# An attention and MLP kernel on one core: the MLP's second layer with two quarters of the tokens in turns, and the first block's first four tiles activated behind the last exponential

## The chip, the cores and the metric

The kernel runs on one core of one Trainium2 chip. The metric is device time in microseconds of one execution. A core has TensorE (PE, with its own weight loads PEld), VectorE (DVE), ScalarE (ACT), GpSimd (POOL) and SyncE (SP), which here issues the transfers. Each engine works through its own list of instructions in order; between engines there are semaphores: an instruction adds to one when it is done, and another engine waits until it has reached a number.

## The reference

There are 64 sequences of 64 tokens with 256 features, 4096 tokens in all. A first small cross attention (stage z here) is followed by two cross-attention layers with 16 heads of 128 and one extra bias key, and then by an MLP. The change lies in the MLP and where it begins:

```python
        res = x
        h = _layer_norm(x, ln2_scale, ln2_offset)
        x = res + _cross_attention(h, xf_2, wq2, bq2, wk2, bk2, wv2, bv2, wo2, bo2, bias_k2, bias_v2)
        h = _layer_norm(x, ln_mlp_scale, ln_mlp_offset)
        h = jax.nn.gelu(h @ w_fc1 + b_fc1, approximate=False) @ w_fc2 + b_fc2
        return x + h
```

`w_fc1` is 256 x 1024 and `w_fc2` is 1024 x 256.

## The kernel before

The tokens are worked in 8 blocks of 512 (`BLOCKS`, `TOK`), four groups of 128 each, which are called quarters here. Every float32 product is made of three matmuls: each operand is split into a high part that the matmul format holds and a low rest, and hi x hi, hi x lo and lo x hi are added in PSUM.

**The attention part** is 128 super-slots (`LAST`), 8 for each of the 16 pairs of layer and block. In slot U, PE issues the logits (L1181), the values of the slot before (L1197), the projections that `projections(U)` lists, each into one of two PSUM banks `ps_pr` in turns (`PLAN`; a use of a bank waits until the use two before it has been read out), and the output product of the slot before (L1213). VectorE takes the maximum and subtracts (L917, L921), ScalarE takes the exponential (L703), and VectorE sums, normalises (L932, both operands in SBUF) and transposes. Then VectorE makes the low part of the context (L911). ScalarE reads the banks out in `evac`.

**The MLP.** The 1024 hidden features are 8 tiles of 128 (`FT`). For each tile the first layer is 6 matmuls of 512 columns (`m_fc1`, printed under L1078); ScalarE applies Gelu with the bias (L643) into one of four slots of `g_raw` and copies the high part to `g_hi` (L647); VectorE subtracts for the low part `g_lo` (`gelu_low`, L862). A slot of `g_raw` is free for tile j when the `g_lo` of tile j - 4 is made. The second layer (`m_fc2`, L1258) has for each quarter p 8 tiles times 3 matmuls of 256 columns, 24 for a quarter and 96 for a block. Quarters 0 and 1 lie in the bank `ps_o[0]`, 2 and 3 in `ps_o[1]`. When a bank is complete VectorE adds it to `x_st` (L997); when both are, SP stores `x_st` and loads the next residual into it, and GpSimd adds the second layer's bias to it (L557, both operands in SBUF). SP also takes the normalised input of the block after next through DRAM, in order to turn it (L397, L401), and ScalarE and VectorE split it (L724, L727, L983).

**Where the MLP begins.** The first block's tiles (uses `("F", j)`) are already projected in the last two slots: tiles 0 and 1 in slot LAST - 2, tiles 2 to 5 in slot LAST - 1, then the transposes `("B", 15)` (L1121), the output product of slot LAST - 2, the last values, tiles 6 and 7, the last output product and `finish` (L1223). VectorE's `x_out` (L901) then empties `ps_o`, and the second layer of block 0 waits for it. ScalarE's order in slot LAST - 1 is context copy, Gelu of tile 2, exponential, Gelu of tiles 3, 4, 5, the copies of B, and a split of a weight piece (`split_high`, L604), which GpSimd's `split_low` (L518, both operands in SBUF) follows. Gelu and Exp are in different tables of ScalarE; a load of a table is put into the list wherever the function changes.

Of the kernel before, what the change touches and what calls it, by code (L numbers as in the profile page):

```python
# [57 lines left out]

BIAS_ROWS = {0: 1, 2: 2, 4: 3, 61: 4, 63: 5, 65: 6, 67: 7}
PARAMETERS = {59: 1, 123: 2}

# [43 lines left out]


Z_SPLITS = {10: ("q", 0), 14: ("k", 0), 18: ("v", 0), 22: ("q", 1)}


def stage_of(U):
# [22 lines left out]
def build(nc, x, ctx, ctx_t, zw, zb, weights, rows, bo, b2, out):  # L135
# [112 lines left out]
    q_mm k_mm v_mm q_ev k_ev v_ev x_raw_ev x_hi_ev x_ev c_hi_ok c_ok bias_col half_done qk_done max_done sub_done exp_done sum_done rec_done norm_done  # L248
    turned pt_ld0 pt_ld1 pv_done cxhi_done cxlo_done o_done pbt_done pbt_hi pbt_ev pbt_copied fin_done xout_done
    m_bld m_xld m_rld m_sto m_st m_mv m_eps m_rs m_xn m_xt m_xt_st m_xt_ld m_xraw m_xhi m_xlo  # L250
    m_fc1 m_gelu m_ghi m_glo m_fc2 m_res m_out""".split()
    S = type("Semaphores", (), {n: nc.alloc_semaphore(n) for n in names})
    z_ld = [S.z_ld0, S.z_ld1, S.z_ld2, S.z_ld3]
    pt_ld = [S.pt_ld0, S.pt_ld1]
# [15 lines left out]
    def evac_of(use):  # L270

        kind, idx = use
        return {"Q": S.q_ev, "K": S.k_ev, "V": S.v_ev, "W": S.w_ev, "R": S.prm_ok, "B": S.pbt_ev, "F": S.m_gelu}[kind], idx + 1

    def ge(engine, sem, value):
        if value > 0:
# [2 lines left out]
    with nc.Block() as block:  # L279
# [287 lines left out]
        def _(e):  # L567
# [44 lines left out]
            def evac(use):  # L612
                kind, idx = use
                bank = PLAN[use][0]
                layer, head = idx // (BLOCKS * H), idx % H
                if kind == "Q":
                    e.wait_ge(S.q_mm, idx + 1)
                    if idx == 0:
                        e.wait_ge(S.z_vmm, ZPAIRS)
                    e.activation(q_sb[:, place(idx), :], ps_pr[bank][:], ACT.Identity,  # L620
                                 bias=parameter(0, layer)[:, head:head + 1]).then_inc(S.q_ev, 1)
                elif kind == "K":
                    e.wait_ge(S.k_mm, idx + 1)
                    e.activation(k_sb[:, idx % HG, :, 0:Q], ps_pr[bank][:].rearrange("p (a c) -> p a c", c=Q),  # L624
                                 ACT.Identity, bias=parameter(1, layer)[:, head:head + 1]).then_inc(S.k_ev, 1)
                elif kind == "V":
                    e.wait_ge(S.v_mm, idx + 1)
                    e.activation(v_sb[:, idx % PAIRS, :], ps_pr[bank][:], ACT.Copy).then_inc(S.v_ev, 1)  # L628
                elif kind == "B":
                    e.wait_ge(S.pbt_done, idx + 1)  # L630
                    ge(e, S.fin_done, idx)
                    e.activation(pbt_sb[0:H + 1, :], ps_pr[bank][0:H + 1, :], ACT.Copy).then_inc(S.pbt_hi, 1)
                    e.wait_ge(S.pbt_hi, idx + 1)
                    e.activation(pbt_sb[64:64 + H + 1, :], pbt_sb[0:H + 1, :].bitcast(F32), ACT.Copy).then_inc(S.pbt_copied, 1)
                elif kind == "F":
                    gelu(0, idx, bank)

            def gelu(b, j, bank):
                n = b * FT + j
                e.wait_ge(S.m_fc1, n + 1)  # L640
                e.wait_ge(S.prm_ok, LAYERS + 1)
                ge(e, S.m_glo, n - 3)
                e.activation(g_raw[:, j % 4, :], ps_pr[bank][:], ACT.Gelu, bias=prm[:, LAYERS % 2, j:j + 1]).then_inc(S.m_gelu, 1)  # L643
                e.wait_ge(S.m_gelu, n + 1)
                if b > 0 and j == 0:
                    e.wait_ge(S.m_fc2, b * 2)
                e.activation(g_hi[:, j, :], g_raw[:, j % 4, :], ACT.Copy).then_inc(S.m_ghi, 1)  # L647
# [46 lines left out]
            def super_slot(U):  # L694
                g, u = U // STEPS, U % STEPS
                uses = projections(U)
                if U >= 1:
                    context_high_of(U - 1, 0)
                    context_high_of(U - 1, 1)

                evac(uses[0])
                e.wait_ge(S.sub_done, U + 1)
                e.activation(s_sb[:], s_sb[:], ACT.Exp, scale=SCALE).then_inc(S.exp_done, 1)  # L703
                for use in uses[1:]:
                    if use != ("F", 6) and use != ("F", 7):
                        evac(use)
                if u == 5:
                    x_high(g + 1)
                if u == 6 and g + 1 < ALL:
                    context_high(g + 1)  # L710
                for n, group in SPLITS.get(U, []):
                    split_high(n, group, stage_of(U))

            for U in range(LAST):
                super_slot(U)
            for b in range(2):
                context_high_of(LAST - 1, b)
            for j in (FT - 2, FT - 1):
                evac(("F", j))

# [15 lines left out]
        def _(e):  # L736
# [90 lines left out]
            def evac(use):  # L827
                kind, idx = use
                bank = PLAN[use][0] if use in PLAN else None
                if kind == "R":  # L830
                    e.wait_ge(S.r_mm, idx + 1)
                    e.tensor_copy(prm[:, idx % 2, :], (ps_pr[bank][:, 0:PRM] if idx else ps_o[1][:, 256:256 + PRM])).then_inc(S.prm_ok, 1)
                    if idx < LAYERS:
                        e.wait_ge(S.consts_ok, 6)
                        e.wait_ge(S.prm_ok, idx + 1)
                        e.tensor_tensor(lmat[:].rearrange("p h c -> p (h c)")[:, 0:H * (H + 1):H + 2],
                                        parameter(3, idx), parameter(4, idx), ALU.subtract)
                        e.tensor_copy(lmat[:, :, H], parameter(4, idx)).then_inc(S.lmat_ok, 1)
                elif kind == "B":
                    e.wait_ge(S.pbt_hi, idx + 1)  # L840
                    e.tensor_tensor(pbt_sb[32:32 + H + 1, :], ps_pr[bank][0:H + 1, :], pbt_sb[0:H + 1, :].bitcast(F32), ALU.subtract).then_inc(S.pbt_ev, 1)
                elif kind == "F":
                    gelu_low(0, idx)
                elif kind == "W":
                    layer, group = idx // GROUPS, idx % GROUPS
                    e.wait_ge(S.w_mm, idx + 1)
                    if group == 0:
                        e.wait_ge(S.bo_ld, layer * 16 + 16)
                    else:
                        e.wait_ge(S.w_ev, idx)  # L850
                    e.tensor_tensor(bw_f[:], ps_pr[bank][0:H + 1, 0:D], bw_f[:], ALU.add).then_inc(S.w_ev, 1)
                    if group == GROUPS - 1:
                        e.wait_ge(S.w_ev, idx + 1)
                        ge(e, S.fin_done, layer * BLOCKS)
                        e.tensor_copy(bw_sb[0:H + 1, :], bw_f[:]).then_inc(S.bw_hi, 1)
                        e.tensor_copy(bw_sb[32:32 + H + 1, :], bw_f[:])
                        e.wait_ge(S.bw_hi, layer + 1)
                        e.tensor_tensor(bw_sb[64:64 + H + 1, :], bw_f[:], bw_sb[0:H + 1, :].bitcast(F32), ALU.subtract).then_inc(S.bw_ok, 1)

            def gelu_low(b, j):  # L860
                e.wait_ge(S.m_ghi, b * FT + (j + 1))
                e.tensor_tensor(g_lo[:, j, :], g_raw[:, j % 4, :], g_hi[:, j, :].bitcast(F32), ALU.subtract).then_inc(S.m_glo, 1)  # L862

            for i in range(2):
# [48 lines left out]
            def super_slot(U):  # L913
# [25 lines left out]
                if u == 1 and g > 0:  # L939
                    x_out(g - 1)  # L940
                for use in projections(U):
                    if use != ("F", 6) and use != ("F", 7):
                        evac(use)
                if u == 2:
                    ln_stats(g + 1)
# [27 lines left out]

            for U in range(LAST):
                super_slot(U)
            context_low_of(LAST - 1)
            for j in (FT - 2, FT - 1):
                evac(("F", j))
            x_out(ALL - 1)

            def m_xlo(b):
# [21 lines left out]
        def _(e):  # L1003
# [246 lines left out]
            output(LAST - 1)  # L1250
            finish(ALL - 1)

            def m_fc2(b, p, tiles):
                t = slice(P * p, P * p + P)
                for j in tiles:
                    w2 = [w["q"][:, 2 + j // HG, D * (j % HG):D * (j % HG) + D] for w in (w_hi, w_lo)]
                    for n, (g, w) in enumerate(((g_hi, w2[0]), (g_hi, w2[1]), (g_lo, w2[0]))):
                        ins = e.matmul(ps_o[p // 2][:, D * (p % 2):D * (p % 2) + D], g[:, j, t], w,  # L1258
                                       start=(j == 0 and n == 0), stop=(j == FT - 1 and n == 2))
                if p % 2 and tiles[-1] == FT - 1:  # L1260
                    ins.then_inc(S.m_fc2, 1)

            e.wait_ge(S.wq_ok, (LAYERS + 1) * GROUPS)
            for b in range(BLOCKS):
# [6 lines left out]
                    e.wait_ge(S.xout_done, ALL)  # L1271
                else:
                    e.wait_ge(S.m_out, b * 2)
                e.wait_ge(S.m_glo, b * FT + (FT - 2))
                m_fc2(b, 0, range(FT - 2))
                for j in (FT - 2, FT - 1):
                    e.wait_ge(S.m_glo, b * FT + (j + 1))
                    m_fc2(b, 0, range(j, j + 1))
                for p in range(1, PAIRS):
                    m_fc2(b, p, range(FT))  # L1280


# [35 lines left out]
```

## Time and profile before

| | us |
|---|---|
| median of 3 runs | 2127.78 |
| lowest and highest | 2125.7, 2128.72 |
| the profiled execution | 2129.63 |
| its span, first to last instruction | 2127.8 |
| PE busy in the span | 2072.2 (97%) |
| DVE, ACT, POOL busy | 1080.2, 1055.3, 312.9 |

Times inside the profile are microseconds from the span's start. Busy time of PE counts matmuls, whose ends are modelled: one of 256 columns is drawn 0.28 us long though the next starts earlier, so pace is read from start to start. The mean granted clock of PE is 0.997 of full speed over the span; 1.00 is 2.4 GHz and 0.50 is 1.2 GHz.

### The profile page before, as it was taken

The numbers are of one execution on the slowest core, as the hardware profiler recorded it, in microseconds if no ns is written. First come the engines' busy times: TensorE is split into PE (matmuls) and PEld (weight loads), VectorE is DVE, ScalarE is ACT, GpSimd is POOL, SyncE is SP. The second block draws the span as 40 slices with busy tenths as digits, with TensorE's granted clock in tenths as the row PEclk, the third lists the DMA queues.
The fourth block names the chain that finished last, engine by engine and source line by source line (L and its number), as shares of the span: only waits on it lengthen the run. The fifth ranks groups of instructions, "written<-read, shape, count | busy, mean of one in ns | idle before, by whom it ended". The sixth has DMA issues, their size and how long they took to land.

```text
span 2127.8 us, 61793 instructions
## 1 busy us (share of the span) xinstructions
PE 2072.2 (97%) x27467; PEld 1791.8 (84%) x27467; DVE 1080.2 (51%) x2062; ACT 1055.3 (50%) x1859; POOL 312.9 (15%) x307
## 2 busy tenths in 40 slices
PE   7888999999999999999999999999999999999999
PEld 5666888888888888888888888888888888888888
DVE  5785445454545454544445444445454545465563
ACT  5776554445454544444544444444444444445544
POOL 6893310000000000001320000000000000011110
PEclk9999999999999999999999999999999999999999
DMA  4521111111121211113421111111111111223432
GB/s 150 168 84 62 22 41 41 42 39 44 35 48 32 44 39 41 40 42 101 120 61 41 41 41 41 41 41 42 40 41 41 42 41 41 62 60 89 119 100 70
DMA packets 308467, 123.97 MB, mean 58 GB/s; under 512 B 243788, under 2 KB 293354, under 8 KB 308202
## 3 DMA queue, kind: packets, MB, share of 16 engines
q1 hardware_dynamic: 308202, 120.02, 21.5%
q8 instruction: 217, 3.56, 0.7%
q14 instruction: 48, 0.39, 0.1%
HBM read 73.83 MB, written 29.36 MB: 48 GB/s over the span
## 4 chain that ended last, share of the span: by engine, by line
PE 92%; POOL 3%; ACT 2%; DVE 2%; issue 1%; DMA 0%; SPq 0%; ACTq 0%; POOLq 0%; DVEq 0%
PE ps_pr L1078 54%; PE ps_o L1213 17%; PE ps_l L1181 7%; PE ps_c L1197 6%; PE ps_o L1258 4%; PE ps_l L1037 1%; ACT z_p L573 1%; DVE g_lo L862 1%; PE ps_o L1070 1%; POOL z_xn L495 1%; PE ps_pr L1128 1%; DVE z_nmx L760 1%; ACT z_pt L581 1%; POOL z_sn L496 1%; POOL z_rs L491 0%
## 5 line engine op out<-in xcount | busy, mean ns | idle before, releaser
L917 DVE TENSOR_REDUCE small<-ps_l 128x8 f32<-128x520 f32 x128 | 89.6, 700 | 573.6 <-PE ps_l L1181 573.6
L692 ACT ACTIVATE cx_hi<-ps_c 128x512 fp32r<-128x512 f32 x254 | 137.9, 595 | 406.2 <-PE ps_c L1197 376.1
L1213 PE MATMUL ps_o<-w_hi_o,cx_hi 128*128 128x256 f32 x1016 | 290.7, 286 | 0.0
L1213 PE MATMUL ps_o<-w_lo_o,cx_hi 128*128 128x256 f32 x1016 | 287.6, 283 | 0.0
L1213 PE MATMUL ps_o<-w_hi_o,cx_lo 128*128 128x256 f32 x1016 | 287.3, 283 | 0.0
L624 ACT ACTIVATE k_sb<-ps_pr,prm 128x512 f32<-128x512 f32 x256 | 176.7, 690 | 174.2 <-PE ps_pr L1078 174.2
L1078 PE MATMUL ps_pr<-h_hi,w_hi_q 128*128 128x512 f32 x640 | 257.4, 402 | 3.6 <-ACT g_raw L643 2.7
L620 ACT ACTIVATE q_sb<-ps_pr,prm 128x512 f32<-128x512 f32 x256 | 176.6, 690 | 161.6 <-PE ps_pr L1078 158.5
L1078 PE MATMUL ps_pr<-h_lo,w_hi_q 128*128 128x512 f32 x640 | 249.7, 390 | 0.4 <-issue 0.4
L1078 PE MATMUL ps_pr<-h_hi,w_lo_q 128*128 128x512 f32 x640 | 249.9, 390 | 0.0
L628 ACT ACTIVATE v_sb<-ps_pr 128x512 f32<-128x512 f32 x256 | 153.3, 599 | 175.0 <-PE ps_pr L1078 175.0
L1078 PE MATMUL ps_pr<-w_hi_v,c_hi 128*128 128x512 f32 x512 | 207.0, 404 | 0.0
L1213 PEld LDWEIGHTS ps_o<-w_hi_o,cx_hi 128*128 128x128 f32 x1016 | 194.8, 192 | 11.7 <-DVE x_st L901 5.7
L1078 PE MATMUL ps_pr<-w_hi_v,c_lo 128*128 128x512 f32 x512 | 199.8, 390 | 0.0
L1078 PE MATMUL ps_pr<-c_hi,w_hi_k 128*128 128x512 f32 x512 | 199.5, 390 | 0.0
L1078 PE MATMUL ps_pr<-w_lo_v,c_hi 128*128 128x512 f32 x512 | 199.5, 390 | 0.0
L1078 PE MATMUL ps_pr<-c_hi,w_lo_k 128*128 128x512 f32 x512 | 199.2, 389 | 0.0
L1078 PE MATMUL ps_pr<-c_lo,w_hi_k 128*128 128x512 f32 x512 | 199.2, 389 | 0.0
L1213 PEld LDWEIGHTS ps_o<-w_lo_o,cx_hi 128*128 128x128 f32 x1016 | 194.8, 192 | 3.5
L1213 PEld LDWEIGHTS ps_o<-w_hi_o,cx_lo 128*128 128x128 f32 x1016 | 194.6, 192 | 0.0
L924 DVE TENSOR_REDUCE small<-s_sb 128x8 f32<-128x520 f32 x128 | 89.0, 695 | 172.5 <-ACT s_sb L703 172.5
L1181 PE MATMUL ps_l<-k_sb,q_sb 64*64 64x65 f32 x8192 | 172.2, 221 | 1.3 <-issue 1.2
(155 smaller groups left out, 3827.7 us busy)
## 6 DMA issues: line engine op xcount, KB each, us to landing
x_st<-x_scratch SPq DMA_DIRECT2D x41, 512.0 KB, 3.8
pt_sb<-s_sb SPq DMA_DIRECT2D x512, 32.0 KB, 2.0
x_turned<-x_st SPq DMA_DIRECT2D x68, 128.0 KB
x_t<-x_turned SPq DMA_DIRECT2D x17, 512.0 KB, 3.8
ct_st<-ctx_t SPq DMA_DIRECT2D x16, 512.0 KB, 4.0
x_scratch<-x_st SPq DMA_DIRECT2D x16, 512.0 KB, 3.0
w_raw_q<-weights SPq DMA_DIRECT2D x12, 512.0 KB, 4.8
z_x<-x SPq DMA_DIRECT2D x32, 128.0 KB, 2.2
```

The lines of the kernel that those rows point to most:

```text
L495: e.tensor_scalar(z_xn[:], z_x[:, i % ZX, :], z_mv[:, par, 0, 0:1], z_rs[:, par, 0:1], ALU.subtract, ALU.mult).then_inc(S.z_norm_x, 1)
L620: e.activation(q_sb[:, place(idx), :], ps_pr[bank][:], ACT.Identity, bias=parameter(0, layer)[:, head:head + 1]).then_inc(S.q_ev, 1)
L624: e.activation(k_sb[:, idx % HG, :, 0:Q], ps_pr[bank][:].rearrange("p (a c) -> p a c", c=Q), ACT.Identity, bias=parameter(1, layer)[:, hea ...
L628: e.activation(v_sb[:, idx % PAIRS, :], ps_pr[bank][:], ACT.Copy).then_inc(S.v_ev, 1)
L692: e.activation(by_batch(context(U)[0], b), ps_c[b][:].rearrange("p (s q) -> p s q", q=Q), ACT.Copy).then_inc(S.cxhi_done, 1)
L917: e.reduce_max(four(mx), logits, AX.X).then_inc(S.max_done, 1)
L924: e.reduce_sum(sm, s_sb[:], AX.X).then_inc(S.sum_done, 1)
L1078: ins = e.matmul(dst, a, b, start=(n == 0), stop=(n == len(terms) - 1))
L1181: ins = e.matmul(ps_l[64 * b:64 * b + 64, i, KEYS * j:KEYS * j + KEYS], q_sb[rows, place(HG * n + j), t:t + Q], k_sb[rows, j, 2 * (p0 + i) ...
L1197: ins = e.matmul(ps_c[b][64 * c:64 * c + 64, o:o + Q], v_sb[r, p0 + i, k:k + 64], pt_sb[r, HG * i + hh, :], start=True, stop=True, skip_gr ...
L1213: ins = e.matmul(ps_o[ph][:, D * i:D * i + D], a[:, i, P * hh:P * hh + P], b[:, hg, D * hh:D * hh + D], start=(hg == 0 and i == 0 and hh = ...
L1258: ins = e.matmul(ps_o[p // 2][:, D * (p % 2):D * (p % 2) + D], g[:, j, t], w, start=(j == 0 and n == 0), stop=(j == FT - 1 and n == 2))
```

## The change

Two things are done.

In the second layer, quarters 0 and 1 are worked in turns: both take their first four tiles, then both the next two, then both the seventh, then both the eighth, each step with a wait for the low part of its last tile. Quarters 2 and 3 follow whole. The flag that starts an accumulation in a bank is now given once a bank.

In the first block, tiles 0 to 3 are copied raw, with the bias, out of their banks into the four slots of `g_raw` (Identity), tiles 0 and 1 in slot LAST - 2, tiles 2 and 3 behind the last exponential. Their Gelu is taken later, in place, from SBUF. The order of the Gelus is `FIRST_TILES` = 0, 1, 4, 5, 2, 3, 6, 7; tiles 4 to 7 are activated out of their banks as before. On ScalarE the order from the last slot is: context copy, exponential, split_high, raw copies of 2 and 3, Gelu and high part of 0, 1, 4, 5, the copies of B, the last context copy, Gelu and high part of 2, 3, 6, 7. VectorE makes the low parts of the first block after the last slot's transposes, and `x_out` behind all eight.

```diff
+RAW = 4
+FIRST_TILES = (0, 1, 4, 5, 2, 3, 6, 7)
...
+def tiles(b):
+    return FIRST_TILES if b == 0 else tuple(range(FT))
...
+        if kind == "F":
+            return (S.m_raw, idx + 1) if idx < RAW else (S.m_gelu, tiles(0).index(idx) + 1)
...
                 elif kind == "F":
-                    gelu(0, idx, bank)
+                    if idx < RAW:
+                        e.wait_ge(S.m_fc1, idx + 1)
+                        e.wait_ge(S.prm_ok, LAYERS + 1)
+                        e.activation(g_raw[:, idx, :], ps_pr[bank][:], ACT.Identity, bias=prm[:, LAYERS % 2, idx:idx + 1]).then_inc(S.m_raw, 1)
+                    else:
+                        gelu(0, idx, bank)
 
             def gelu(b, j, bank):
-                n = b * FT + j
-                e.wait_ge(S.m_fc1, n + 1)
-                e.wait_ge(S.prm_ok, LAYERS + 1)
-                ge(e, S.m_glo, n - 3)
-                e.activation(g_raw[:, j % 4, :], ps_pr[bank][:], ACT.Gelu, bias=prm[:, LAYERS % 2, j:j + 1]).then_inc(S.m_gelu, 1)
+                n = b * FT + tiles(b).index(j)
+                if b == 0 and j < RAW:
+                    e.wait_ge(S.m_raw, j + 1)
+                    e.activation(g_raw[:, j % 4, :], g_raw[:, j % 4, :], ACT.Gelu).then_inc(S.m_gelu, 1)
+                else:
+                    e.wait_ge(S.m_fc1, b * FT + j + 1)
+                    ge(e, S.m_glo, n - 3 if b > 0 else tiles(0).index(j - 4) + 1)
+                    e.activation(g_raw[:, j % 4, :], ps_pr[bank][:], ACT.Gelu, bias=prm[:, LAYERS % 2, j:j + 1]).then_inc(S.m_gelu, 1)
...
-                evac(uses[0])
+                if U < LAST - 1:
+                    evac(uses[0])
                 e.wait_ge(S.sub_done, U + 1)
                 e.activation(s_sb[:], s_sb[:], ACT.Exp, scale=SCALE).then_inc(S.exp_done, 1)
-                for use in uses[1:]:
-                    if use != ("F", 6) and use != ("F", 7):
+                if U < LAST - 1:
+                    for use in uses[1:]:
                         evac(use)
...
             for U in range(LAST):
                 super_slot(U)
+            for j in range(2, RAW):
+                evac(("F", j))
+            for j in (0, 1):
+                gelu(0, j, None)
+            for j in (4, 5):
+                evac(("F", j))
+            evac(("B", ALL - 1))
             for b in range(2):
                 context_high_of(LAST - 1, b)
+            for j in (2, 3):
+                gelu(0, j, None)
             for j in (FT - 2, FT - 1):
                 evac(("F", j))
...
             for U in range(LAST):
                 super_slot(U)
+            for j in tiles(0)[0:4]:
+                gelu_low(0, j)
+            evac(("B", ALL - 1))
             context_low_of(LAST - 1)
-            for j in (FT - 2, FT - 1):
-                evac(("F", j))
+            for j in tiles(0)[4:]:
+                gelu_low(0, j)
             x_out(ALL - 1)
...
                         ins = e.matmul(ps_o[p // 2][:, D * (p % 2):D * (p % 2) + D], g[:, j, t], w,
-                                       start=(j == 0 and n == 0), stop=(j == FT - 1 and n == 2))
+                                       start=(p % 2 == 0 and j == 0 and n == 0), stop=(j == FT - 1 and n == 2), skip_group_check=True)
...
-                e.wait_ge(S.m_glo, b * FT + (FT - 2))
-                m_fc2(b, 0, range(FT - 2))
-                for j in (FT - 2, FT - 1):
-                    e.wait_ge(S.m_glo, b * FT + (j + 1))
-                    m_fc2(b, 0, range(j, j + 1))
-                for p in range(1, PAIRS):
+                for first, end in ((0, 4), (4, 6), (6, 7), (7, 8)):
+                    e.wait_ge(S.m_glo, b * FT + end)
+                    for p in range(2):
+                        m_fc2(b, p, tiles(b)[first:end])
+                for p in range(2, PAIRS):
                     m_fc2(b, p, range(FT))
```

## Rows read from the trace of the kernel before

**Rows 1.** The page's chain that ended last, by engine.
```profile
PE 92%; POOL 3%; ACT 2%; DVE 2%; issue 1%; DMA 0%; SPq 0%; ACTq 0%; POOLq 0%; DVEq 0%
```

**Rows 2.** The chain in order of time (start, us, what), the MLP.
```profile
1947.54 11.75 PE ps_o L1258 x96
1959.29 10.92 PE ps_pr L1078 x48
...
2124.61 0.02 issue
```

**Rows 3.** PE's instructions, blocks 1 and 4 (start, us, what, [idle before <-releaser]).
```profile
1959.13 0.40 PE L1078 MATMUL ps_pr<-h_hi,w_hi_q 128*128 128x512 f32 x1
...
1970.03 0.28 PE L1258 MATMUL ps_o<-w_hi_q,g_hi 128*128 128x256 f32 x1
...
1972.43 0.28 PE L1258 MATMUL ps_o<-w_hi_q,g_lo 128*128 128x256 f32 x1
1974.08 0.39 PE L1258 MATMUL ps_o<-w_hi_q,g_hi 128*128 128x256 f32 x1 [1.38 <-DVE g_lo L862]
...
2043.12 0.36 PE L1258 MATMUL ps_o<-w_hi_q,g_hi 128*128 128x256 f32 x1 [1.59 <-DVE g_lo L862]
```

**Rows 4.** Groups of PE, 1959.13 to 2124.7 (busy, mean ns | idle before).
```profile
L1258 PE MATMUL ps_o<-w_hi_q,g_hi 128*128 128x256 f32 x224 | 63.9, 285 | 6.7 <-DVE g_lo L862 6.7
```

**Rows 5.** Instructions of VectorE and GpSimd at the end of block 1's first layer.
```profile
1970.26 0.69 DVE L862 TENSOR_TENSOR g_lo<-g_raw,g_hi 128x512 fp32r<-128x512 f32 x1 [0.67 <-ACT g_hi L647]
...
1971.10 2.38 POOL L557 TENSOR_TENSOR x_st<-x_st,b_bc 128x1024 f32<-128x1024 f32 x1 [13.38 <-DMA x_st<-x_scratch]
...
1971.62 2.41 DVE L862 TENSOR_TENSOR g_lo<-g_raw,g_hi 128x512 fp32r<-128x512 f32 x1 [0.67 <-ACT g_hi L647]
```

**Rows 6.** ScalarE's instructions in and behind the last slot.
```profile
1928.21 1.28 ACT L703 ACT_TABLE_LOAD   x1
1929.51 0.64 ACT L703 ACTIVATE s_sb<-s_sb 128x520 f32<-128x520 f32 x1
1930.16 1.28 ACT L643 ACT_TABLE_LOAD   x1
...
1936.96 1.06 ACT L604 ACTIVATE w_hi_q<-w_raw_q 128x1024 fp32r<-128x1024 f32 x1
1939.88 1.09 ACT L692 ACTIVATE last_hi<-ps_c 128x512 fp32r<-128x512 f32 x2 [1.86 <-PE ps_c L1197]
...
1943.52 0.63 ACT L647 ACTIVATE g_hi<-g_raw 128x512 fp32r<-128x512 f32 x1
```

**Rows 7.** PE's instructions in and behind the last slot.
```profile
1932.20 0.50 PE L1078 MATMUL ps_pr<-h_hi,w_hi_q 128*128 128x512 f32 x1 [2.67 <-ACT g_raw L643]
...
1934.21 1.06 PE L1121 MATMUL ps_pr<-ident,pb_sb 128*17 128x128 f32 x4
...
1938.65 1.16 PE L1197 MATMUL ps_c<-pt_sb,v_sb 64*64 64x64 f32 x64
```

**Rows 8.** A group of the page, whole span (busy, mean ns | idle before).
```profile
L620 ACT ACTIVATE q_sb<-ps_pr,prm 128x512 f32<-128x512 f32 x256 | 176.6, 690 | 161.6 <-PE ps_pr L1078 158.5
```

**Rows 9.** VectorE's instructions in and behind the last slot.
```profile
1926.02 0.70 DVE L921 TENSOR_TENSOR s_sb<-ps_l,small 128x520 f32<-128x520 f32 x1
...
1931.23 0.68 DVE L932 TENSOR_TENSOR s_sb<-s_sb,small 128x512 f32<-128x512 f32 x1
...
1946.15 1.29 DVE L901 TENSOR_TENSOR x_st<-ps_o,x_st 128x512 f32<-128x512 f32 x2 [1.27 <-PE ps_o L1223]
```

**Rows 10.** Stretches: us, busy of PE, PEld, DVE, ACT, POOL, granted clock, DMA share, GB/s.
```profile
1932.90:1936.40 3.50, 3.50 (x16) 2.81 (x15) 3.50 (x7) 3.00 (x6) 0.00 (x0) 0.52 0.17 28
...
1959.10:2124.70 165.60, 158.78 (x1010) 143.24 (x1008) 88.84 (x144) 89.01 (x130) 23.81 (x17) 1.00 0.35 98
```

**Rows 11.** VectorE's normalise and GpSimd's weight split in an earlier slot.
```profile
1062.44 2.95 DVE L932 TENSOR_TENSOR s_sb<-s_sb,small 128x512 f32<-128x512 f32 x1
...
1062.43 2.41 POOL L518 TENSOR_TENSOR w_lo_o<-w_raw_o,w_hi_o 128x1024 fp32r<-128x1024 f32 x1
```

More of the change, by code:

```diff
@@ L250, in build @@
     m_bld m_xld m_rld m_sto m_st m_mv m_eps m_rs m_xn m_xt m_xt_st m_xt_ld m_xraw m_xhi m_xlo
-    m_fc1 m_gelu m_ghi m_glo m_fc2 m_res m_out""".split()
+    m_fc1 m_raw m_gelu m_ghi m_glo m_fc2 m_res m_out""".split()
     S = type("Semaphores", (), {n: nc.alloc_semaphore(n) for n in names})
@@ L272, in evac_of @@
         kind, idx = use
-        return {"Q": S.q_ev, "K": S.k_ev, "V": S.v_ev, "W": S.w_ev, "R": S.prm_ok, "B": S.pbt_ev, "F": S.m_gelu}[kind], idx + 1
+        if kind == "F":
+            return (S.m_raw, idx + 1) if idx < RAW else (S.m_gelu, tiles(0).index(idx) + 1)
+        return {"Q": S.q_ev, "K": S.k_ev, "V": S.v_ev, "W": S.w_ev, "R": S.prm_ok, "B": S.pbt_ev}[kind], idx + 1
     def ge(engine, sem, value):
@@ L841, in evac @@
                     e.tensor_tensor(pbt_sb[32:32 + H + 1, :], ps_pr[bank][0:H + 1, :], pbt_sb[0:H + 1, :].bitcast(F32), ALU.subtract).then_inc(S.pbt_ev, 1)
-                elif kind == "F":
-                    gelu_low(0, idx)
                 elif kind == "W":
@@ L860, in gelu_low @@
             def gelu_low(b, j):
-                e.wait_ge(S.m_ghi, b * FT + (j + 1))
+                e.wait_ge(S.m_ghi, b * FT + (tiles(b).index(j) + 1))
                 e.tensor_tensor(g_lo[:, j, :], g_raw[:, j % 4, :], g_hi[:, j, :].bitcast(F32), ALU.subtract).then_inc(S.m_glo, 1)
@@ L941, in super_slot @@
                 for use in projections(U):
-                    if use != ("F", 6) and use != ("F", 7):
+                    if use[0] != "F" and use != ("B", ALL - 1):
                         evac(use)
@@ L1251, in _, with m_fc2 @@
             finish(ALL - 1)
-            def m_fc2(b, p, tiles):
+            def m_fc2(b, p, part):
                 t = slice(P * p, P * p + P)
-                for j in tiles:
+                for j in part:
                     w2 = [w["q"][:, 2 + j // HG, D * (j % HG):D * (j % HG) + D] for w in (w_hi, w_lo)]
@@ L1258, in m_fc2 @@
                         ins = e.matmul(ps_o[p // 2][:, D * (p % 2):D * (p % 2) + D], g[:, j, t], w,
-                                       start=(j == 0 and n == 0), stop=(j == FT - 1 and n == 2))
-                if p % 2 and tiles[-1] == FT - 1:
+                                       start=(p % 2 == 0 and j == 0 and n == 0), stop=(j == FT - 1 and n == 2), skip_group_check=True)
+                if p % 2 and part[-1] == FT - 1:
                     ins.then_inc(S.m_fc2, 1)
```

## The prediction

> **What bounds the kernel now.** I read the page's chain of work first. TensorE (PE) is 92% of it [rows 1], so only time in which PE stands still, or work that PE must wait for, can move the end. The change touches the last softmax slot and the MLP behind it; I read the chain from there on [rows 2]. From the first MLP block's second layer (1947.54) to the end it is second-layer runs of 96 matmuls (11.75 us) and first-layer runs of 48 (10.92 us for block 1). The reader is to see how little else there is: seven blocks, 1 to 7, lie between 1959.29 and 2124.61, 165.32 us.
>
> Then PE's own instructions in blocks 1 to 7 [rows 3]. Block 1's second layer begins at 1970.03; 18 matmuls of quarter 0 (tiles 0 to 5) and three for tile 6 are issued by 1972.43, that is 20 steps in 2.40 us, 0.12 us each. The next starts at 1974.08, after 1.38 us idle, released by VectorE's g_lo: the wait for tile 7. In block 4 the idle time, 1.59 us, comes directly at the start, for tile 5. Over the seven blocks VectorE's g_lo is the releaser of 6.7 us of idle time of the second layer [rows 4], about one such stretch in each.
>
> Why is g_lo late? In block 1 GpSimd's residual add runs from 1971.10 to 1973.48, and the g_lo of tile 7 that starts at 1971.62 takes 2.41 us against 0.69 for the one before it [rows 5]. An operation of VectorE with two operands in SBUF that starts inside one of GpSimd's finishes after it.
>
> **Part one: two quarters in turns.** Removed: the order in which quarter 0 must go through tiles 6 and 7 before quarter 1 begins. Added: nothing; the same 96 matmuls with their weight loads, in the same banks. Bank 0 (quarters 0 and 1) still completes at the 48th matmul and bank 1 at the 96th, so the two output adds and their transfers keep their places relative to the matmuls.
>
> Where does PE need each tile now, counted from the second layer's start T? Tiles 0 to 3 at T; 4 and 5 after 24 matmuls, T + 2.88; 6 after 36, T + 4.32; 7 after 42, T + 5.04. Block 1's T is 1970.03 and its stretched tile 7 ends at 1974.03, T + 4.00: 1.04 us of cover. Block 4's tile 5 ends just before 2043.12, and its T is that minus 1.59, so T + 1.5 against 2.88. An undisturbed tile 7 costs one Gelu (0.69), one copy (0.63) and one g_lo (0.69), some 2.2 us behind its matmuls. So I cost every one of the seven waits at nothing; if the cover were gone, the old price would return.
>
> What is won is the block's length over 48 + 96 matmuls without a pause. Block 1's first layer is from 1959.13 to 1970.03 [rows 3], 10.90 us; 96 steps of 0.12 are 11.52. Seven times 22.42 is 156.94, against 165.32: **8.4 us**. It is more than the 6.7 us idle because each wait also lets the pipe drain and start again. If a switch between quarters cost the few hundredths that are seen at a first matmul, it would be 7.9 (11.59 in place of 11.52).
>
> What is late next? GpSimd's add hangs on the previous block's output store and SP's queue, which stands behind VectorE's transposes late in the second layer, and these follow ScalarE and GpSimd, not PE's pause. The next block now begins 1.2 us sooner, so the add falls some 1.2 us later in it, on tile 6 or 7 rather than on 5 or 6. That is block 1's case, with its 1.04 us of cover. The next block's h_lo follows this block's last g_lo on VectorE and has the rest of the second layer, over 7 us, as cover.
>
> **Part two: the first block.** Before, ScalarE loads the Exp table (1928.21), runs Exp (1929.51), loads the Gelu table (1930.16, 1.28 us) [rows 6]; PE stands still for 2.67 us until tile 3 leaves its bank (1932.20), and the transposes B start at 1934.21 [rows 7]. Now tiles 0 and 1 leave raw, with Identity: 0.69 us, the price of the q copies of the same form [rows 8]. Two table loads of 1.28 go, and one remains. The added work is four raw copies of 0.69; the Gelus of tiles 0 to 3 then run from SBUF, for which I take Exp's 0.64. Step by step:
>
> - max and subtract end at 1926.72 [rows 9], Exp runs to 1927.4, 2.75 us earlier than before. split_high of q's last piece (1.06) now stands ahead of tiles 2 and 3, to 1928.45; raw copies to 1929.15 and 1929.85. PE's pace in the first layer is 10.90 us over 48, 0.227 each; the old idle began at 1929.53 behind tile 4, so tile 3 is done at about 1927.9, and PE then waits 1.3 us for the first raw copy.
> - PE issues tiles 4 and 5 by 1931.9. The bank of B belongs to tile 4, and tile 4 is now third in the Gelu order: load to 1931.15, tiles 0 and 1 (four operations of about 0.64) to 1933.7, Gelu of 4 to 1934.4. So B starts at 1934.4, **0.2 us later** than before, after some 2.4 us idle. Behind ScalarE's queue at this point are tile 5, B's copies and the last context copy; all are done before values ends.
> - From B to the start of the last values it was 4.44 us (1934.21 to 1938.65); I keep that.
> - Behind values ScalarE has the context copy (1.09) and then four tiles, 2, 3, 6, 7, instead of two that it did while waiting for PE: four times 1.3 with hand-overs, then g_lo 0.69, then x_out, which now stands behind the last g_lo, 1.29 [rows 9]. From the context copy's start that is 8.2 to 8.5 us; before it was 1947.54 - 1939.88 = 7.66. **+0.6 us**; finish on PE decided before (x_out at 1946.15, 6.3 us after the context copy's start); now the last g_lo ends some 7 us after it and decides.
>
> The two unknowns. (a) The clock: after the 2.67 us idle the granted clock was 0.52 from 1932.9 to 1936.4 [rows 10], nearly all of it at 1.2 GHz instead of 2.4, that is some 1.6 us lost, of which 1.05 behind B (28 steps of 0.12 would be 3.4, and 4.44 were taken). The idles of 1.38 to 1.59 in the MLP cost no clock: 1.00 from 1959.1 on, 2.4 GHz. The new idles, 1.3 and 2.4, lie between: -1.0 if the clock holds, +0.6 if the whole loss falls behind B; I take no change, as 2.4 is nearer to 2.67. (b) The collision: GpSimd's split of q's last piece now starts when ScalarE's split ends, 1.06 us behind Exp and give or take 0.1; VectorE's normalise (L932, 1931.23) starts 1.08 us behind Exp's end (1930.15) [rows 6, 9]. When the two started 0.01 us apart, L932 took 2.95 us instead of 0.68 [rows 11]. That would end VectorE's slot 2.3 us later and with it the g_lo of tile 0, which the Gelu of tile 4 must await (g_raw slot 0): B 1.0 us later. It is nearly a toss-up; I take no collision and keep +1.0 as a bound.
>
> One rule is weighed here. The trace has a table load at 1.28 us with the next activation 0.02 us behind it [rows 6]. The Trainium skill (ScalarE: Activation LUTs, What ACT_TABLE_LOAD costs) puts 1.38 us of drain on top, 2.66 us a switch; by it the load ahead of tile 0 would push B by another 1.4 and the sum would be 6.2 rather than 7.6 gained.
>
> **The sum.** 8.4 - 0.2 - 0.6 = **7.6 us** off. Profiled execution: span 2127.8 to 2120.2, its time 2129.63 to 2122.0. That execution lies 1.85 us above the median of the runs, 2127.78, so the median should come to **2120.2**.
>
> **The rivals.**
> 1. The first block costs more: collision and full clock loss, +1.0 + 0.6, and the slow end of the tail, +0.2. Gain 5.8, time 2122.0. For it: start times within 0.1 us, and two idles instead of one. Against: the clock loss can as well fall away. 0.25.
> 2. The first block gains: the clock holds. Gain 8.6, time 2119.2. For it: two idles, each shorter than the 2.67, with 2.7 us of work between. 0.15.
> 3. Half of the waits come back: the add falls so late that tile 7 is ready after T + 5.04 in three or four blocks. It needs an add that starts after T + 2.5; block 1 shows T + 1.07, the other blocks, whose stretch ends before tile 6 or at tile 5, earlier ones, and the shift of 1.2 us brings them no further than block 1. Gain 4, time 2124; inside 0.2%. 0.06.
> 4. Slower: turning between quarters hurts PE. Two quarters with four pieces each make 8 pieces where there were two, and every piece begins behind a wait. If PE paused at each and the clock fell to half in one second layer after another, each block would lose up to 11.5 us; one such block turns the sum, and 1.1 of them (12 us) make it slower by over 0.2%. Against: the first layer changes bank every 6 matmuls at full clock [rows 10], and the old order changed quarter without any pause. The Trainium skill (TensorE: Matmul & The Clock Gate, A second HAM failure mode: psum-queue depth-cycling) tells of a kernel in which cycling through banks did this; by it the time would be 2130 or more. 0.04.
>
> **How the numbers follow.** Forecast 0.50, rivals 0.25, 0.15, 0.06, 0.04. What a measurement of this kernel can tell from no change is about 0.2%, 4.3 us: under 2123.5 is faster. Forecast and rivals 1 and 2 lie below it; with the runs' own spread of 1.5 us about the median rival 1 leaks over a little. Faster 0.87, same 0.09, slower 0.04. The range goes from rival 2 with the spread (2117.7) to the threshold's far side, 2123.8, which takes in rival 1 with the spread.
>
> **What would show it.** Right: no idle of PE in the second layer of blocks 1 to 7, block period 22.4 us; one table load, after tile 3's raw copy; Exp ending at about 1927.4; PE idle about 1.3 ahead of tile 4 and 2.4 ahead of B; the MLP's first matmul at about 1948.3; g_lo still stretched where the add runs. Wrong: any g_lo wait of PE beyond block 0, L932 at 2.9 us in the last slot, a second-layer run of 96 above 11.8 us, or a clock below 1.00 in the MLP.

## The result: 5.4 us faster, and the first block costs more than forecast

| | before | changed |
|---|---|---|
| median of 15 runs, us | 2128.46 | 2123.08 |
| lowest and highest, us | 2125.7, 2129.66 | 2121.46, 2125.0 |
| profiled execution, its span, us | 2129.63, 2127.8 | 2123.65, 2121.9 |

The ratio is 0.9976, with a 95% interval of 0.9968 to 0.9984: 3.4 to 6.8 us faster. The time forecast was 2120.2, the range 2117.7 to 2123.8. The median lies in the range and 0.4 us under the 2123.5 that the prediction took as its bound for faster. The direction was right and the gain smaller than the 7.6 us forecast; the term that missed most lies in the second part, and it was the one that I had called a toss-up and put at nothing.

The changed kernel's chain of work in order of time (start, us, what), from the last slot's values to the end; the lines for [rows 2]:

```profile
1924.33 0.93 PE ps_c L1226 x64
1925.27 0.51 PE ps_l L1210 x32
1925.78 0.02 issue
...
1927.27 0.65 ACT s_sb L722
...
1928.99 2.90 DVE s_sb L958
...
1934.39 0.60 DVE g_lo L888
...
1935.08 0.70 ACT g_raw L661
1935.77 0.04 issue
1935.82 0.77 PE ps_pr L1150 x4
1936.58 4.22 PE ps_o L1242 x24
1940.80 1.09 PE ps_c L1226 x64
...
1949.92 11.75 PE ps_o L1288 x96
1961.67 10.91 PE ps_pr L1107 x48
1972.58 11.51 PE ps_o L1288 x96
1984.09 10.91 PE ps_pr L1107 x48
...
2118.62 0.02 issue
```

From 1961.67 on the reader is to see PE alone: 48 and 96 matmuls in turns, 10.91 and 11.51 us. Seven blocks end at 2118.62: 156.95 us where there were 165.32, that is **8.37 us less**. The same group of PE's instructions as in [rows 4], now 1961.5 to 2118.7, has no idle time:

```profile
L1288 PE MATMUL ps_o<-w_hi_q,g_hi 128*128 128x256 f32 x224 | 63.4, 283 | 0.0
```

The tail of the first block is the other half. PE's instructions that begin behind idle time, from 1917 to the end (all of them; compare [rows 3, 7]):

```profile
1929.48 0.50 PE L1107 MATMUL ps_pr<-h_hi,w_hi_q 128*128 128x512 f32 x1 [0.80 <-ACT g_raw L649]
1935.82 0.77 PE L1150 MATMUL ps_pr<-ident,pb_sb 128*17 128x128 f32 x4 [3.28 <-ACT g_raw L661]
1949.92 0.36 PE L1288 MATMUL ps_o<-w_hi_q,g_hi 128*128 128x256 f32 x1 [1.73 <-issue]
```

The transposes B wait 3.28 us, not 2.4. VectorE and GpSimd at that time show why (compare [rows 11]):

```profile
1928.91 0.17 DVE L957 TENSOR_TENSOR pb_sb<-s_sb,small 128x8 f32<-128x8 f32 x1
1928.99 2.88 DVE L958 TENSOR_TENSOR s_sb<-s_sb,small 128x512 f32<-128x512 f32 x1
...
1928.93 2.40 POOL L528 TENSOR_TENSOR w_lo_q<-w_raw_q,w_hi_q 128x1024 fp32r<-128x1024 f32 x1 [14.65 <-ACT w_hi_q L614]
```

GpSimd's weight split started 0.06 us ahead of VectorE's normalise, which took 2.88 us instead of 0.68. VectorE's later work moved with it, among it the g_lo of tile 0, whose slot of `g_raw` the Gelu of tile 4 needs; and B's bank is free only when that Gelu has read it. ScalarE stood still for it:

```profile
1935.08 0.69 ACT L661 ACTIVATE g_raw<-ps_pr,prm 128x512 f32<-128x512 f32 x1 [1.28 <-DVE g_lo L888]
```

And the granted clock fell behind B this time (the columns of [rows 10]):

```profile
1936.40:1939.90 3.50, 3.50 (x19) 3.50 (x19) 2.06 (x3) 2.34 (x5) 0.00 (x0) 0.55 0.62 197
```

**The account.** I measure the tail from the end of the last logits to the second layer's first matmul. Before it ran from 1925.22 to 1947.54, 22.32 us; now from 1925.78 to 1949.92, 24.14 us: **1.82 longer**. B starts 10.04 us into the tail instead of 8.99 (+1.05); B to values, which start at 1940.73 in PE's own rows, takes 4.91 instead of 4.44 (+0.47); values to the second layer takes 9.19 instead of 8.89 (+0.30). The stretch ahead of the tail, which the change doesn't touch, was 0.56 longer in this execution. -8.37 + 1.82 + 0.56 = -5.99 us, which is the difference of the spans within their rounding.

### The profile page after: what moved, and what is told of

Same layout as the page of the kernel before. It is cut to its first block, busy times and chain, and to the rows that moved or that the text cites. A ratio compares the mean times of both kernels' runs of the same rounds, so it can differ in the third digit from the quotient of the medians.

```text
span 2121.9 us, 61795 instructions
## 1 busy us (share of the span) xinstructions
PE 2071.9 (98%) x27467; PEld 1793.8 (85%) x27467; DVE 1083.2 (51%) x2062; ACT 1054.4 (50%) x1861; POOL 312.3 (15%) x307
## 4 chain that ended last, share of the span: by engine, by line
PE 93%; POOL 3%; ACT 2%; DVE 1%; issue 1%; DMA 0%; SPq 0%; ACTq 0%; POOLq 0%; DVEq 0%
PE ps_pr L1107 55%; PE ps_o L1242 18%; PE ps_l L1210 7%; PE ps_c L1226 6%; PE ps_o L1288 4%; PE ps_l L1066 1%; ACT z_p L583 1%; PE ps_o L1099 1%; POOL z_xn L505 1%; PE ps_pr L1157 1%; DVE z_nmx L788 1%; POOL z_sn L506 1%; ACT z_pt L591 1%; POOL z_rs L501 0%; PE ps_o L1252 0%
```

## The experiments

Each is compared with runs of the kernel before on the same chip. A chip's series has its own medians; those of before were 2128.23 us for part one alone, part two alone, the split put back and B behind the output product, and 2128.6 us for the other four. Two things keep medians and single profiles from being compared closely. The stretch ahead of the tail, where no edit changes PE's list, ended between 1922.33 and 1925.78 us in the ten profiled executions, latest in the changed kernel's, and no run here shows what sets it. And the granted clock falls in some executions and not in others. So the terms of the tail are compared where both profiles have no fall in it: part two alone, 22.64 us, is the yardstick for what is done to the changed kernel.

### Part one alone

```diff
-                e.wait_ge(S.m_glo, b * FT + (FT - 2))
-                m_fc2(b, 0, range(FT - 2))
-                for j in (FT - 2, FT - 1):
-                    e.wait_ge(S.m_glo, b * FT + (j + 1))
-                    m_fc2(b, 0, range(j, j + 1))
-                for p in range(1, PAIRS):
+                for first, end in ((0, 4), (4, 6), (6, 7), (7, 8)):
+                    e.wait_ge(S.m_glo, b * FT + end)
+                    for p in range(2):
+                        m_fc2(b, p, range(first, end))
+                for p in range(2, PAIRS):
                     m_fc2(b, p, range(FT))
```

> The kernel before with part one alone (quarters 0 and 1 in turns), the first block as before. My theory (part one is worth 8.4 us, part two costs some 1.8): no wait of PE for g_lo in blocks 1 to 7, seven blocks in 156.9 us, time 8.4 us under before, ratio 0.9961, and faster than the changed kernel by about 2 to 3 us. Rival (the two parts each give about half of the 5.4 us): ratio 0.9987, slower than the changed kernel.

Measured: 2119.39 us (2118.72 to 2119.64), ratio 0.9957 (0.9945 to 0.997). No wait for g_lo is left; the second layer of block 7 ends at 2113.70, 156.95 us behind block 1's start at 1956.75. The tail is 21.20 us instead of 22.32: the clock did not fall in it in this execution, and the wait of 2.67 us ahead of tile 5 is there as before. So part one is worth all of the gain and more, and a fall of the clock makes about 1.1 us of difference between two executions of the same tail. The time is 3.7 us under the changed kernel's, more than the 2 to 3 expected.

### Part two alone

The changed kernel with the old order of the quarters and its waits.

> The changed kernel with the old order of the second layer, so part two alone. My theory: the g_lo waits are back in blocks 1 to 7 (6.7 us idle, 8.4 us in all), and the first block's tail is 1.8 us longer than before (B later by 1.0, half-clock stretch behind B 0.5, x_out chain 0.2); ratio 1.0009, with 1.0 us more or less by the clock. Rival (the first block's part gains too): ratio below 0.9995.

Measured: 2130.82 us (2126.98 to 2132.49), ratio 1.0009 (1.0001 to 1.0018). 5.6 us of idle time for g_lo are back in the blocks, and the seven blocks take 164.55 us, 7.6 more than in the changed kernel where I had expected 8.4. The tail is 22.64 us without a fall of the clock in it; against the first experiment's 21.20, the same condition, part two costs 1.44 us. The rival is out: the second part loses. Put beside the changed kernel's 24.14, a fall of the clock behind B costs 1.5. The profiled execution, 2127.95 us, is one of three at 2127.0 to 2128.2; the other eight lie at 2130.2 to 2132.5, and no profile shows what they lost.

### ScalarE's split of q's last piece put back behind the copies of B

```diff
+                if U < LAST - 1:
-                for n, group in SPLITS.get(U, []):
-                    split_high(n, group, stage_of(U))
+                    for n, group in SPLITS.get(U, []):
+                        split_high(n, group, stage_of(U))
...
             evac(("B", ALL - 1))
+            split_high("q", 3, LAYERS)
             for b in range(2):
                 context_high_of(LAST - 1, b)
```

> The changed kernel with ScalarE's split of q's last piece put back behind the copies of B. My theory (the collision of GpSimd's split with L958, the normalise, holds VectorE for 2.2 us and with it the Gelu of tile 4): the normalise takes 0.68 us, raw copies of tiles 2 and 3 come 1.06 us earlier, PE idle ahead of B falls from 3.3 to about 1.3 to 2.3, B starts 1.9 us earlier, time 1.9 to 2.5 us under the changed kernel. Rival (tile 4 is late because ScalarE has the table load and four operations ahead of it, whatever VectorE does): B earlier by the 1.06 us of the split alone, and time 1.0 us under the changed kernel; third, the clock decides and nothing is seen in time.

Measured: 2119.61 us (2119.55 to 2119.76), ratio 0.9959 (0.9946 to 0.9971). The normalise is back at 0.69 and B waits 2.28 us; the two lines are VectorE's and PE's:

```profile
1926.98 0.69 DVE L960 TENSOR_TENSOR s_sb<-s_sb,small 128x512 f32<-128x512 f32 x1
...
1931.82 0.61 PE L1152 MATMUL ps_pr<-ident,pb_sb 128*17 128x128 f32 x4 [2.28 <-ACT g_raw L661]
```

B starts 8.10 us into the tail instead of 10.04, 1.94 earlier, as my theory had it and not 1.06. The tail is 20.70 us. In this execution the clock fell in block 0's second layer instead, which took 13.23 us rather than 11.75. By the medians the gain on the changed kernel is some 3.5 us, more than expected. Between the two profiled executions it is 4.0: 3.44 in the tail and 2.06 in the stretch ahead of it, which the edit doesn't touch, less 1.48 for the fall in block 0. How the 3.5 of the medians divide over the edit, the clock and that stretch stays open; 1.94 is what the tail shows without a fall (22.64 to 20.70).

### GpSimd's low split made to wait, ScalarE's order untouched

```diff
+                if U == LAST - 1:
+                    e.wait_ge(S.turned, LAST)
                 for n, group in SPLITS.get(U, []):
                     split_low(n, group, stage_of(U))
```

> The changed kernel with GpSimd's low split of q's last piece made to wait until VectorE's last transposes are done; ScalarE's order is untouched. This parts the collision from the order of ScalarE. My theory: normalise 0.68 us, the Gelu of tile 4 follows ScalarE's own queue, B 0.9 to 1.0 us earlier than in the changed kernel's frame (PE idle ahead of B 3.3 to 2.4), time 1 us under the changed kernel, up to 2.5 if the clock holds as well. Rival (the split placed early on ScalarE is all that counts): no change of B.

Measured: 2120.22 us (2119.29 to 2123.11), ratio 0.9962 (0.9949 to 0.9976). This parts the two causes that the experiment before moved together. With ScalarE's order unchanged the normalise takes 0.68, B waits 2.36 us and starts 9.08 us into the tail, 0.96 earlier. GpSimd's split then met cx_lo, one of whose inputs is in PSUM and whose two instructions took their usual 1.25 us, and the g_lo of tile 0, both of whose inputs are in SBUF:

```profile
1929.19 2.38 POOL L528 TENSOR_TENSOR w_lo_q<-w_raw_q,w_hi_q 128x1024 fp32r<-128x1024 f32 x1 [16.80 <-DVE s_sb L964]
...
1929.04 1.25 DVE L939 TENSOR_TENSOR cx_lo<-ps_c,cx_hi 128x512 fp32r<-128x512 f32 x2
1930.75 1.98 DVE L890 TENSOR_TENSOR g_lo<-g_raw,g_hi 128x512 fp32r<-128x512 f32 x2 [0.46 <-ACT g_hi L667]
...
1932.22 0.69 ACT L663 ACTIVATE g_raw<-ps_pr,prm 128x512 f32<-128x512 f32 x1 [0.32 <-DVE g_lo L890]
```

Two g_lo in 1.98 us, against 1.27 for the same two in the changed kernel, and ScalarE's Gelu of tile 4 waited 0.32 us for the first of them: the collision was moved, and made smaller, not removed. Less that 0.32, B would start 8.76 us into the tail; so would it in the changed kernel less the 1.28 that its ScalarE waited for g_lo. By this estimate from the two waits the collision's full price is 1.28 of the 1.94 us, and the split ahead of the raw copies has the other 0.66: less than its own 1.06, in part because without it the raw copy of tile 3 waits 0.24 us for PE. By the medians the gain is 2.9 us where 2.5 at most was expected; 1.9 lies between the two profiles ahead of the tail.

### The residual add made to wait, on the kernel before

```diff
                 e.wait_ge(S.m_rld, n * 16)
+                e.wait_ge(S.m_glo, n * FT)
                 e.tensor_tensor(x_st[:], x_st[:], b2_bc[:].unsqueeze(1).to_broadcast([P, PAIRS, D]), ALU.add).then_inc(S.m_res, 1)
```

> The kernel before, with GpSimd's residual add of each MLP block made to wait until all eight g_lo of that block are there. My theory (the waits of the second layer come from g_lo being held by the add, not from the pace of ScalarE and VectorE): no g_lo above 0.7 us in the MLP, the seven waits shrink from 6.7 us to under 0.5 us in all, seven blocks in about 157 to 158 us, time 7.5 to 8.4 us under before, with the old order of the quarters. Rival (tiles 6 and 7 are late by the chain Gelu, copy, subtract alone): waits stay at 0.3 us and more in each block, gain under 4 us; second rival: the add now lands late enough to hold the output adds, and a new wait takes the place of the old.

Measured: 2120.17 us (2118.47 to 2121.4), ratio 0.9957 (0.9945 to 0.997). All 64 g_lo take 0.67 to 0.70 us (the row gives min, median and max in ns), where the longest of the kernel before took 2735 ns:

```profile
L863 DVE TENSOR_TENSOR g_lo<-g_raw,g_hi x64: 673/693/695, 1918.0 to 2103.2; 128x512 fp32r<-128x512 f32 x64
```

No idle time of PE is left in the seven blocks, for g_lo or in its place for the output adds: the second layer of block 7 ends at 2113.34, 156.95 us behind block 1's first layer at 1956.39. One wait on GpSimd gives what the new order gives, so the waits of [rows 3, 4] were the add's doing. The new order doesn't prevent the stretched g_lo (the changed kernel's still reach 2825 ns); it asks for it later.

### A turn at every matmul

```diff
+                for j in part:
+                    w2 = [w["q"][:, 2 + j // HG, D * (j % HG):D * (j % HG) + D] for w in (w_hi, w_lo)]
+                    for n, (g, w) in enumerate(((g_hi, w2[0]), (g_hi, w2[1]), (g_lo, w2[0]))):
+                        for p in range(2):
+                            ins = e.matmul(ps_o[0][:, D * p:D * p + D], g[:, j, P * p:P * p + P], w,
+                                           start=(p == 0 and j == 0 and n == 0), stop=(j == FT - 1 and n == 2), skip_group_check=True)
```

> The changed kernel with quarters 0 and 1 changed at every matmul, 48 turns a block instead of 8. My theory (a turn costs nothing): the run of 96 stays at 11.51 to 11.52 us and the time that of the changed kernel within 1.5 us. Rival 4 of the prediction (turning makes PE pause or its clock fall): every turn of 0.02 us would add 1 us a block, 8 us in all, and a granted clock below 1.00 would be seen in the MLP.

Measured: 2123.09 us (2121.28 to 2124.95), ratio 0.9973 (0.9962 to 0.9985), the changed kernel's time. In the chain, the turned half of a block (L1298) beside the untouched half (L1288):

```profile
1970.21 5.75 PE ps_o L1298 x48
1975.96 5.76 PE ps_o L1288 x48
```

The granted clock is 1.00 from 1948 to 2118. Rival 4 is out at 48 turns a block. In the tail this execution repeats the changed kernel's: 24.06 us, the normalise held, a fall of the clock behind B.

### B behind the output product

```diff
-            for use in uses[0:5]:
+            for use in uses[0:4]:
                 project(use)
             output(LAST - 2)
+            project(uses[4])
```

> The changed kernel with PE's transposes B issued behind the output product of slot LAST - 2 instead of ahead of it. My theory (PE stands still ahead of B only because B's bank belongs to tile 4, and 2.9 us of matmuls behind it wait for nothing): idle ahead of B falls from 3.3 us to 0.4 to 1, values start about 3.0 us earlier (held then by the transfer of the probabilities, near 1937.5), the half-clock stretch goes or shrinks; time 3 to 3.5 us under the changed kernel. Rival (the tail is bound by ScalarE's queue or by the clock, not by PE's wait): under 1 us.

Measured: 2121.15 us (2120.43 to 2123.3), ratio 0.9967 (0.9955 to 0.998). A miss: some 2 us by the medians instead of 3 to 3.5. B doesn't wait any more, but the output product does:

```profile
1933.10 0.39 PE L1242 MATMUL ps_o<-w_hi_o,cx_hi 128*128 128x256 f32 x1 [1.91 <-DVE cx_lo L937]
...
1945.94 0.55 PE L1289 MATMUL ps_o<-w_hi_q,g_hi 128*128 128x256 f32 x1 [1.86 <-issue]
```

I had said that the matmuls behind B wait for nothing. They wait for the low part of the context, which VectorE makes behind the held normalise. Values start 12.16 us into the tail instead of 14.95, and the clock then fell in block 0's second layer (13.25 us), which gave 1.5 back. Against part two alone the tail is 1.14 us shorter.

### The tail reworked

```diff
                 super_slot(U)
+                if U == LAST - 2:
+                    e.wait_ge(w_ld["q"][3], (LAYERS + 1) * 16)
+                    e.wait_ge(w_hi_ok["q"], LAYERS * GROUPS + 3)
+                    e.tensor_copy(w_hi["q"][:, 3, :], w_raw["q"][:, 3, :]).then_inc(w_hi_ok["q"], 1)
...
-            for j in tiles(0)[4:]:
+            for j in tiles(0)[4:7]:
                 gelu_low(0, j)
-            x_out(ALL - 1)
+            e.wait_ge(S.fin_done, ALL)
+            e.wait_ge(S.res_ld, ALL * 16)
+            for i, done in enumerate((S.x_half, S.xout_done)):
+                dst = x_st[:, 2 * i:2 * i + 2, :].rearrange("p a d -> p (a d)")
+                e.tensor_tensor(dst, ps_o[i], dst, ALU.add).then_inc(done, 1)
+            gelu_low(0, FT - 1)
```

ScalarE's split goes, B goes behind the output product as above, and PE waits for `x_half` ahead of quarter 0 and for `xout_done` ahead of quarter 2.

> The changed kernel with the first block's tail reworked by what the runs showed: the high split of q's last piece is made by VectorE in its idle time ahead of the last slot (so GpSimd's low split comes there too, away from the normalise), B is issued behind the output product of slot LAST - 2, and x_out stands ahead of the last g_lo and frees each bank by itself. My theory: PE idle ahead of B gone or under 0.5 us, idle ahead of the MLP's second layer 0.8 us instead of 1.7, from the last logits to the second layer 17.5 to 18.5 us instead of 22.6 to 24.1; time 2115 to 2117. Rival (the transfer of the probabilities or ScalarE's queue holds the tail): 2118 to 2119, with a wait of the last values or of the last context copy in place of B's.

Measured: **2115.9 us** (2115.58 to 2116.17), ratio 0.9939 (0.9926 to 0.9951), faster than both kernels. These are all the idle times of PE from 1915 to the end, and the split in its new place:

```profile
1930.05 0.39 PE L1252 MATMUL ps_o<-w_hi_o,cx_hi 128*128 128x256 f32 x1 [0.69 <-DVE cx_lo L938]
1941.86 0.36 PE L1299 MATMUL ps_o<-w_hi_q,g_hi 128*128 128x256 f32 x1 [0.83 <-issue]
...
1918.01 2.39 POOL L528 TENSOR_TENSOR w_lo_q<-w_raw_q,w_hi_q 128x1024 fp32r<-128x1024 f32 x1 [5.91 <-DVE w_hi_q L1006]
```

The tail is 18.28 us, 5.9 under the changed kernel's, and no fall of the clock lies in it; against part two alone it is 4.36. PE's wait ahead of the second layer went from 1.73 to 0.83 us. The three edits were not run singly, so how the rest divides among them is not shown.

| kernel | time, us | tail begins, us | tail, us | B into the tail | clock falls |
|---|---|---|---|---|---|
| before | 2128.46 | 1925.22 | 22.32 | 8.99 | in the tail |
| changed | 2123.08 | 1925.78 | 24.14 | 10.04 | in the tail, behind B |
| part one alone | 2119.39 | 1923.80 | 21.20 | 8.48 | no |
| part two alone | 2130.82 | 1924.00 | 22.64 | 10.04 | no |
| split late | 2119.61 | 1923.72 | 20.70 | 8.10 | in block 0's second layer |
| low split waits | 2120.22 | 1923.88 | 21.68 | 9.08 | no |
| add late, on the kernel before | 2120.17 | 1922.33 | 22.31 | 8.89 | in the tail |
| turn at every matmul | 2123.09 | 1923.50 | 24.06 | 10.04 | in the tail, behind B |
| B behind output | 2121.15 | 1924.44 | 21.50 | 11.63 | in block 0's second layer |
| tail reworked | 2115.90 | 1923.58 | 18.28 | 9.44 | no |

## Why the prediction was partly right

**Part one, 8.4 us: right.** Measured 8.37. The tiles' due times held too: block 1's stretched tile 7 (from 1974.01, 2.19 us) ended 3.6 us behind the second layer's start in the chain (1972.58), against 5.04 allowed. No wait took the place of the old ones, and rival 3 did not happen. That the add would fall some 1.2 us later held only in part: reckoned from when PE was through the first layer, it came 0.7 to 1.8 us later in blocks 2, 3, 5 and 6, as before in 4 and 7, and 0.2 earlier in block 1. The latest start was 0.66 us behind the second layer's, far from the 2.5 at which rival 3 would begin.

**B 0.2 us later: wrong, it was 1.05.** This is the step that failed: "It is nearly a toss-up; I take no collision". The collision was in every profile that has the changed order of the splits (the changed kernel, part two alone, B behind output, a turn at every matmul: 2.89 or 2.90 us in the chain each time, with GpSimd 0.05 or 0.06 us ahead), so it was no toss-up but an order that repeats; the prediction's own times, 1.06 and 1.08 us behind Exp, had GpSimd first too. Its price was put too low as well: 1.28 us, not 1.0. That B came only 1.05 later is owed to an error the other way: without the collision it would have started 8.76 us into the tail, 0.2 earlier than before and not 0.2 later. ScalarE's split and raw copies overlapped where I had summed them: the Gelu of tile 0 began 5.54 us into the tail, where the prediction's times had 5.93. PE's first wait was 0.80 us, not 1.3: tile 3 is done some 0.3 later than I worked out (1929.53 less six steps of 0.227 is 1928.17, not 1927.9), and the raw copies came 0.2 sooner. It was hidden anyway, since B decides.

**The clock: taken as no change, +0.47.** The fall came, and fell wholly behind B. The bound of +0.6 covered it. This term differs between executions: in part two alone, with the same instructions up to that point, there was no fall, and B to values took 3.41 us. As far as these runs show, which of the two an execution meets is chance.

**Values to the second layer: +0.6 forecast, +0.30 measured.** ScalarE's activations followed each other with overlap where I had counted hand-overs.

So the profiled execution was rival 1, both of its terms, on top of a right part one; it was given 0.25, and a time of 2122.0. The gain forecast was 7.6 us. The tail cost 1.8 where I had 0.8, the stretch ahead 0.56 where I had nothing, and the two profiled executions lie 1.17 and 0.57 us above their medians, which takes another 0.6: 5.4. The median of before itself rose by 0.7, from 2127.78 in three runs to 2128.46 in fifteen.

**The rule weighed.** The one table load left takes 1.28 us with the Gelu 0.01 us behind it (1930.03, then 1931.32); the Trainium skill's further 1.38 us (ScalarE: Activation LUTs, What ACT_TABLE_LOAD costs) is not seen here, and the measurement decides. That the 6.2 us worked out by it lies nearer to the gain than 7.6 is accident: the load was not what cost more. On the collision, GPSIMD Engine Reference, Specifications, of the Trainium skill says that GpSimd's SBUF interfaces are shared with VectorE, with contention where VectorE's instruction has two inputs in SBUF; the 2.88 us normalise agrees. So does the experiment that made GpSimd's split wait: beside it the g_lo were stretched (1.98 us for two), and the cx_lo, with one input in PSUM, were not (1.25 us for two).

## What to carry to other kernels

When an instruction of one engine is moved, follow what it releases on a third: here a split moved on ScalarE moved GpSimd's, and that one landed on VectorE's normalise, which PE's bank waited for. Where two start times come out within 0.1 us of each other and one outcome costs 1 us on the path, don't take the cheap side; move one of them where its partner idles: the normalise was back at 0.68 or 0.69 us in all three kernels in which the split was moved. And a late operand can be asked for later or made on time: both gave the same 8.4 us.

## What was not expected of the hardware

The fall of the granted clock to 1.2 GHz moves between executions. It came in the tail (before, changed, add late, a turn at every matmul), in the 96 matmuls behind a wait of 1.73 or 1.86 us (13.23 and 13.25 us instead of 11.75), or not at all behind the same wait of 3.28 us that the changed kernel has (part two alone). What decides it is not shown here. One fall costs 1.1 to 1.5 us, a fifth or more of the 5.4 us that this change moved, so two profiles of one execution each can't be compared closer than that; the tail's own terms can.
